# Five products of an image on VectorE instead of three on VectorE and two on GpSimd

## The diff under test

The widened gates are written to PSUM, in partitions 64 to 95 of the bank that already holds the image's values in partitions 96 to 127. VectorE makes all three products by gates, reading the gates from PSUM, and GpSimd's loop is gone. The semaphore `xa3_ready` goes with it, and VectorE waits once, ahead of its loop, for the products of the first part (`xa1_ready`).

```diff
-        wide_scope = ExitStack()
-        wide3 = sb("wide3", [P, 2, 3 * XM * XM], scope=wide_scope)[2 * DS:3 * DS, :, :]
-        wide_scope.close()
...
         def gates(p, u):
 
-            return wide3[:, p, :].rearrange("p (y x) -> p y x", y=XM)[:, 0:(H - u + 2) // 3, 0:W]
+            return wide3(p).rearrange("p (y x) -> p y x", y=XM)[:, 0:(H - u + 2) // 3, 0:W]
+
+        def wide3(p):
+
+            return ps[2 * DS:3 * DS, 6 + p, 0:3 * XM * XM]
...
             def widen(b, p):
 
-                wait_at_least(act, xa3_ready, b - 1)
-                act.sem_inc(act_chain, 1)
                 wait_at_least(act, xa4_ready, b - 1)
                 act.sem_inc(act_chain, 1)
-                copy(wide3[:, p, :].rearrange("p (a o) -> p a o", o=3),
+                copy(wide3(p).rearrange("p (a o) -> p a o", o=3),
...
             def chunk_in(n, s):
 
                 if n % 2 == 0:
-                    pe.wait_ge(xa3_ready, n // 2 + 1)
                     pe.wait_ge(xa4_ready, n // 2 + 1)
...
             dve.wait_ge(part_ld, V4_IN)
+            dve.wait_ge(xa1_ready, 2 + B)
...
                     for u in range(2):
                         tt(o[:, :, u, :, :], o[:, :, u, :, :], val, ALU.mult)
-                    tt(third(img, 2), third(img, 2), gates(p, 2), ALU.mult).then_inc(xa4_ready, 1)
+                    for u in range(3):
+                        ins = tt(third(img, u), third(img, u), gates(p, u), ALU.mult)
+                    ins.then_inc(xa4_ready, 1)
...
-            def gated3(b, p):
-
-                wait_at_least(pool, xa3_ready, b)
-                pool.wait_ge(wide3_ready, b + 1)
-                link.alone()
-                img = res[2 * DS:3 * DS, bass.ds(b * HW, HW)]
-                link(g.tensor_tensor(third(img, 0), third(img, 0), gates(p, 0), ALU.mult))
-                g.tensor_tensor(third(img, 1), third(img, 1), gates(p, 1), ALU.mult).then_inc(xa3_ready, 1)
```

More of the change, by code:

```diff
@@ L327, in build @@
         xm_ready, gate_ready = sem("xm_ready"), sem("gate_ready")
-        xa4_ready, xa3_ready = sem("xa4_ready"), sem("xa3_ready")
+        xa4_ready = sem("xa4_ready")
         mask_ready, mask_st, v4_ready, wide3_ready = (sem(n) for n in ("mask_ready", "mask_st", "v4_ready", "wide3_ready"))
```

## The computation

```python
x1, x2, x3, x4 = jnp.split(x, 4, axis=1)
...
gate = jax.nn.sigmoid(bn(xh1 + xw1 + xh2 + xw2))      # 11 x 11 per channel
ri = jnp.arange(H) * hs // H                          # row y takes gate row y // 3 (nearly)
ci = jnp.arange(W) * ws // W
xa3 = x3 * gate[:, :, ri][:, :, :, ci]
...
xa4 = maxunpool2x2(bn(xg), idx1)                      # 16 x 16 values spread to 32 x 32
x_att = jnp.concatenate([xa1, xa2, xa3, xa4], axis=1)
return x + conv(jax.nn.relu(bn(conv(x_att, mlp_w1))), mlp_w2)
```

## Baseline

| what | before |
|---|---|
| time, median of three | 2694.44 us |
| the profiled execution: its time, its span | 2683.65 us, 2681.8 us |
| busy share of the span: TensorE, VectorE, ScalarE, GpSimd | 90%, 67%, 47%, 50% |
| VectorE's product by gates: first and last start | 419.7 us, 516.4 us |
| TensorE waiting for VectorE's product by gates (L1134, from 370 to 530 us) | 25.6 us |
| TensorE waiting for GpSimd's product by gates (the same) | 3.9 us |

### One profiled run, no edit

The page is one execution under the profiler, slowest core; times in us unless marked ns, Lnnn a source line. Parts: engine busy times, 40 slices in busy tenths (PEclk is TensorE's granted clock), DMA queues, the critical chain, the costliest instruction groups (busy, mean ns, idle before and its releaser), DMA issues. The chain is left out here.

```text
span 2681.8 us, 54382 instructions
## 1 busy us (share of the span) xinstructions
PE 2401.4 (90%) x16356; PEld 2059.6 (77%) x16356; DVE 1788.3 (67%) x3922; ACT 1249.3 (47%) x1847; POOL 1353.7 (50%) x1227
## 2 busy tenths in 40 slices
PE   3778986899959999999999999999995999999945
PEld 0224426777749999999999999999994999999944
DVE  4897465666655766677667666776653788888843
ACT  3663775677733333333333333333331666666623
POOL 1774454467642544554455445544542566666620
PEclk9898988999979999999999999999996999999965
DMA  8444965012243000000000000000001555555459
GB/s 190 123 124 98 245 177 178 17 63 70 71 174 114 19 18 10 17 18 18 10 17 18 18 9 18 18 14 8 15 12 43 159 167 165 166 169 166 140 181 320
DMA packets 94422, 239.99 MB, mean 89 GB/s; under 512 B 21978, under 2 KB 36830, under 8 KB 93665
## 3 DMA queue, kind: packets, MB, share of 16 engines
q1 hardware_dynamic: 66272, 173.43, 22.2%
q10 hardware_dynamic: 10752, 33.04, 3.8%
q0 software_dynamic: 17280, 32.32, 3.3%
HBM read 143.25 MB, written 95.42 MB: 89 GB/s over the span
## 5 line engine op out<-in xcount | busy, mean ns | idle before, releaser
L921 ACT ACTIVATE pt<-ps 128x512 f32<-128x512 f32 x512 | 299.7, 597 | 485.1 <-PE ps L1000 470.9
L1241 PE MATMUL ps<-va,pt 128*128 128x129 f32 x4096 | 498.0, 274 | 0.0
L2074 POOL DMA_INDIRECT slots_x<-xg,sslot x248 | 245.9, 991 | 477.9 <-DVE sslot L1816 356.2
L1241 PEld LDWEIGHTS ps<-va,pt 128*128 128x128 f32 x4096 | 480.7, 191 | 3.5
L2100 POOL DMA_INDIRECT y_tok<-ye,ids x284 | 282.5, 995 | 193.2 <-DVE ye L1895 103.0
L1752 DVE TENSOR_REDUCE nmax<-ps 128x1 f32<-128x1024 f32 x256 | 305.3, 1213 | 12.1 <-PE ps L1252 11.8
L998 PE MATMUL ps<-qt,xt 128*128 128x256 f32 x1024 | 296.5, 290 | 1.5 <-DVE qt L1824 1.4
L1000 PE MATMUL ps<-qt,xt 128*128 128x256 f32 x1024 | 289.1, 282 | 0.0
L999 PE MATMUL ps<-qt,xt 128*128 128x256 f32 x1024 | 289.0, 282 | 0.0
L972 ACT ACTIVATE hm<-ps,wr 128x512 f32<-128x512 f32 x284 | 193.6, 690 | 168.3 <-PE ps L1000 167.9
L1352 PE MATMUL ps<-w_sb,hm 128*128 128x128 f32 x2272 | 265.1, 275 | 0.0
(11 more groups left out here) (353 smaller groups left out, 5342.8 us busy)
## 6 DMA issues: line engine op xcount, KB each, us to landing
wr<-in_w_rows SPq DMA_DIRECT2D x71, 578.0 KB
slots_x<-blank SPq DMA_DIRECT2D x108, 216.0 KB, 3.3
xe<-slots_x SPq DMA_DIRECT2D x71, 288.0 KB
xin<-in_x SPq DMA_DIRECT2D x32, 512.0 KB, 3.3
y_tok<-zeros SPq DMA_DIRECT2D x64, 256.0 KB, 2.1
hm<-y_tok SPq DMA_DIRECT2D x32, 512.0 KB, 4.9
out<-ot ACTq DMA_DIRECT2D x32, 512.0 KB, 4.6
xc<-in_x SPq DMA_DIRECT2D x32, 256.0 KB, 12.7
```

The source lines that it names most:

```text
L921: nc.scalar.activation(pt[:, qq % 2, 2 * kp:2 * kp + 2, :], ps[:, 4 + kp % 2, :].rearrange("p (k n) -> p k n", k=2), ACT.Exp).then_inc(exp ...
L1241: ins = mm(ps[:, 6 + q % 2, 0:C + 1], pt[:, q // 2 % 2, k, q % 2 * P:(q % 2 + 1) * P], va[:, k, :], start=(k == 0), stop=(k == TILES - 1))
L2074: g.indirect_dma_start(slots_x, bass.IndirectOffsetOnAxis(sslot[:, k:k + 1], 0), rows_of(b)[:, k, :], None, bounds_check=SLOTS - 1, oob_is ...
```

## A guess before measuring

The prediction took a ScalarE-products-TensorE loop over two images to bound the stage of products. Longer VectorE products add 0.44 us a turn, 0.22 us an image, 7 us over 32 images, giving 2701.5 us, range 2694 to 2708.

## Timing with the edit

Change in run time: +0.41%.

The kernel takes 2703.6 us, the median of seven runs (2701.48 to 2706.96); the kernel before took 2693.46 us on the same chips (seven runs). The ratio is 1.0041 with a 95% interval of 1.0029 to 1.0052, so the change costs 10 us by the medians, and 8 to 14 by the interval. That is slower by more than 0.3%, though the interval begins just under it.

What follows compares the result with a forecast made beforehand.

Steps and rivals of the forecast that it cites:

- a loop over two images sets the pace: Stage of products: ScalarE widens image b+2 only after copying b's transposed chunks; one turn is 6.23 us, 3.12 an image.
- GpSimd's products were not in the loop: Stage of products: GpSimd's two products run beside VectorE's and end sooner, so taking them off GpSimd removes nothing.
- a 0.94 us that is long for 320 elements and comes back in part: VectorE's third product by gates takes 0.94 us before the change; part of that is regained.
- The price of a product: VectorE's product from PSUM: about 172 ns plus 1.01 ns an element, 0.53 us for 352 elements, 0.50 for 320.
- the line through the two PSUM rows: VectorE's PSUM product times, 690 ns for 512 elements and 1208 ns for 1,024, used to price a product.
- The new sum: VectorE's products in one turn: 1.30 + 0.53 + 0.53 + 0.50 less 0.1 to 0.2 overlap, about 2.70 us.
- The case for a faster kernel: GpSimd silent, VectorE products under 0.4 us, gates written faster: loop 0.2 us shorter, kernel 2691 us; over 0.3% faster, chance 0.05.
- with full overlap: Stage of products: a loss of 5 us if the products overlap fully, against about 10 us with no overlap.
- the loop still bounds, and not VectorE: Stage of products after the change: VectorE is busy 2.7 of 3.3 us, so the loop remains the bound.
- the change acts only in the stage of products: The change acts only in the stage of products and moments, where 32 images pass through ScalarE, products and TensorE.
- the sum of 7 us: Stage of products: the loop grows by 0.44 us, 0.22 us an image, 7 us over 32 images.
- The likeliest case: Whole kernel: time within 0.3% of before, chance 0.55; slower by over 0.3% had 0.40.

Runs made afterwards that it cites:

- the before family: The kernel before and three kernels made from it: ScalarE's order changed (2677.2 us), GpSimd's two products left out (2683.4 us), eight more VectorE instructions (2695.21 us).

## Looking back

### Why the prediction was right in the stage and low in the whole

The measured outcome, 10 us more, has two causes. The main one is the loop of the stage of products: the products became longer in a loop that closes over two images, and the stage grew from 109.56 to 116.00 us, by 6.4 us. The second lies in the attention layer, whose code did not change: an idle stretch of VectorE, once in each loop body, moved to a place ahead of work that TensorE waits for, and a body took 77.12 us instead of 76.75, 5.2 us over 14 bodies. In the two profiles the whole stretch from the MLP to the experts grew by 4.0 us, as the part of it ahead of these bodies was 1.3 us shorter, within what it varies by. So the two causes give 10.4 to 11.6 us, inside the interval of 8 to 14.

- **That a loop over two images sets the pace** (ScalarE widens the gates of the image after next only behind the copies that wait for the products of this one). Right. With ScalarE widening the next gates between the two chunk copies instead of behind both, the stage fell from 116.0 to 97.8 us after the change and from 109.6 to 96.3 before it, with no instruction shortened.
- **That GpSimd's products were not in the loop.** Right in that they ended ahead of VectorE's, by 0.34 or 0.35 us in all 32 images (451.55 and 451.90 us in one). But they were in it through VectorE's third product: with GpSimd's two left out, that product fell from 0.94 to 0.48 us and the stage by 8.1 us. The prediction had this as a 0.94 us that is long for 320 elements and comes back in part. The Trainium skill (SBUF — State Buffer, section "SBUF: two separate sides") says that a VectorE operation with two SBUF inputs and a GpSimd operation that reads SBUF take the shared port pair in turn, each for its whole length. The trace agrees: the product with both operands in SBUF was the one stretched, always to 0.34 or 0.35 us behind the end of GpSimd's (0.13 us sooner than if its own 0.48 us had begun there), and the products with an operand in PSUM took 690 ns with GpSimd running and without.
- **The price of a product.** 0.53 and 0.50 us were forecast by the line through the two PSUM rows, 0.515 and 0.478 measured. The new sum was forecast at about 2.70 us and is 2.68. The turn was to grow by 0.44 us and grew by 0.37, the stage by 7 us and grew by 6.4. ScalarE's writing of the gates became 34 ns shorter (502 to 468), which the sum had left out. The case for a faster kernel asked for products under 0.4 us; none was, the shortest took 0.478. How the 5 us "with full overlap" were reached is not told.
- **That the loop still bounds, and not VectorE.** Right: VectorE needs 2.71 us an image back to back, and the pace was 3.30. With one product left out the stage lost 7.2 us, half of what VectorE alone as the bound would give.
- **That the change acts only in the stage of products.** This is the step that failed: the sum of 7 us was taken for the whole, and the attention layer, with the same code, took about 5 us more. The trace of before had the idle stretch of 0.5 us in the attention layer, once in 76.75 us, and could not have told where the eight instructions that VectorE's program has more after the change would put it. Eight more instructions of another kind, outside the stage, put it in the same harmful place in the kernel before (body 77.11 us, kernel 3 us slower) and took it out of it in the kernel after (body 76.77 us). What makes the stretch stays open.
- **The time and the chances.** 2703.6 us lies in the range of 2694 to 2708, above the 2701.5. The likeliest case was put within 0.3%, at 0.55, and the measured 1.0041 is beyond it. 6.4 us alone would have been 0.24%; the part in the attention layer carried it over the line. That the time still fell in the range is in part luck: the sum had no term for a cost in another layer, and the range happened to have room for it.

### What to carry to other kernels

Where no engine is full, look for the loop that closes over the buffers and add up one turn; an operation moved onto an engine inside it costs its length divided by the images that the turn covers, however idle that engine is. Look first at the order of the work that closes the loop: ScalarE's order was worth 13 to 18 us of the stage here, more than twice the 6.4 us that the change cost it. And compare the stages that a change does not touch, too: when a profile differs by a constant amount in each body of an unchanged loop, look for one idle stretch that has moved, and put a few instructions ahead of the loop before you count the difference as the price of the change.

### What the runs showed of the hardware

- VectorE had one unexplained idle stretch in each body of a long loop, about 0.35 us beyond the usual step, at a place that depends on how many instructions its program has ahead of the loop: with none, eight and sixteen more than in the kernel before it stood in three different places, and with four more it was not to be seen. With sixteen more a second stretch, of 0.6 to 0.9 us, stood in most bodies. What makes the stretch was not shown, only that the number of instructions in the program moves it and that it costs 0 or 5 us by where it falls.
- VectorE's operations on 128x512 elements with two SBUF operands took mostly either 0.69 or 2.7 to 2.9 us in the stage ahead of the products, where GpSimd multiplies 32x1024 elements beside them in 2.3 to 3.4 us. Which of them were hit differed between the profiles, though their code up to there does the same, and so did the start of the stage of products: 417.2, 419.2, 424.4 and 426.2 us in the four profiles of the before family. The number hit does not tell the start, as it was 10 in the profile that started at 417.2 us and 10 in one that started at 427.8. The stage waits for the transfer of the fourth part's values, issued at 410.05 us in before and at 418.71 us in after, behind 27.7 us of issues of other transfers in both. Whether the stretched operations make the spread of 7 us between runs of one kernel was not tested.
